# Running the last feed-forward's routed experts on token rows sorted by expert

### What is the reference?

```python
def _L1_ffn_ref(x, router_w, router_b, w1, b1, w2, b2, sw1, sb1, sw2, sb2):
    # x (4, 512, 256); router_w (256, 64); w1 (64, 256, 64); w2 (64, 64, 256)
    # sw1 (2, 256, 512); sw2 (2, 512, 256)
    xf = x.reshape(-1, d_)
    probs = softmax(xf @ router_w + router_b)
    tw, ti = top_k(probs, 8)
    tw = tw / sum(tw, axis=-1, keepdims=True)
    routed = 0
    for e in range(64):
        h = silu(xf @ w1[e] + b1[e]) @ w2[e] + b2[e]
        cw = sum(where(ti == e, tw, 0.0), axis=-1)
        routed += cw[:, None] * h
    shared = sum over 2 of silu(xf @ sw1 + sb1) @ sw2 + sb2
    return routed + shared

x = x + _L1_xattn_ref(_layernorm(x), ctx, ctx, mask, Wq, Wk, Wv, Wo, bo)
x = x + _L1_ffn_ref(_layernorm(x), ...)
```

### What does the change do?

The routed experts no longer run on all tokens. The 64 experts form 32 pairs, with 128 hidden columns a pair. The tokens form two groups (sequences 0 and 1, sequences 2 and 3). In each group every (token, chosen expert) gets a row in a DRAM table `zs2` of 95 blocks of 128 rows, in which each pair of experts begins at a new block; the normalised token rows are scattered there by indirect DMA, 8 times for each tile of 128 tokens. A loop over 190 blocks loads a block, turns it, multiplies it by the pair's first weights (copied out of a resident table by the block's owner, in one plain float32 product each, no high and low part), applies SiLU and a sign comparison that keeps the half of the hidden rows that belongs to the row's own expert, multiplies by the pair's second weights and stores the block in `ys2`. Indirect DMAs gather each token's 8 result rows, and VectorE adds them into X with the token's weights, in order. Each table has 12,160 rows of 1 KB, 12.5 MB; `x_fill` zeroes `zs2` inside the head attention. The router, the ranks, the positions and the scatter of group 0 run inside the head attention at fixed places (`SLOT` on TensorE; the `routing` functions). The feed-forward is then: shared units 0 and 1, with the router of sequences 2 and 3; the loop of 190 blocks, with the planning and scatter of group 1 in its first half and the gather and sums of group 0 in its second; shared units 2 to 7, beside the gather of group 1 and four of its eight tiles' sums, the other four after the last unit. In units 2 to 7 ScalarE, not GpSimd, makes the high part.

```diff
-G1 = E1 * H1 // 512
-GS = ES * HS // 512
+NP = E1 // 2
+XT_N = NT // 2
+NX = (XT_N * P * TOP1 + NP * (P - 1)) // P
+GXN = 2 * NX
+NXC = -(-NX // 4)
+NYX = 4
...
-        wscratch = nc.dram_tensor("wscratch", [G1 * 8, B * S], F32).ap()
+        zs2 = [nc.dram_tensor(f"zs2{g}", [NX * P, D], F32).ap() for g in range(2)]
+        ys2 = [nc.dram_tensor(f"ys2{g}", [NX * P, D], F32).ap() for g in range(2)]
...
-        GD = GS + G1
-        DU = GD * B
+        DU = ES * B
+        FIRST = 2
...
+        def x_fill(sp, g, part):
+            if g == 0 and part == 0:
+                wait_from(sp, XR["zero"], 1)
+            n0, n1 = part * 12, min(part * 12 + 12, NX)
+            sp.dma_start(zs2[g][n0 * P:n1 * P].rearrange("(n p) d -> p n d", p=P),
+                         x_zero[:, :].unsqueeze(1).to_broadcast([P, n1 - n0, D])).then_inc(XR[f"fill{g}"][0], 16)
+        def x_positions(pool, g):
+            wait_from(pool, XR["plan"], g * PL_N + PL_N)
+            wait_from(pool, XR["rank"], 2 * g + 2)
+            pool.tensor_tensor(x_rk[:, :, :], x_rk[:, :, :],
+                               x_st[:, :, :].rearrange("p n s -> p (n s)").unsqueeze(1).to_broadcast([P, XT_N, E1]), ALU.add
+                               ).then_inc(XR["pos"][0], 1)
+            wait_from(pool, XR["pos"], 2 * g + 1)
+            pool.tensor_tensor(x_rk[:, :, :], x_rk[:, :, :], x_m[:, :, :].bitcast(F32), ALU.mult).then_inc(XR["pos"][0], 1)
+        def x_places(dve, g):
+            wait_from(dve, XR["pos"], 2 * g + 2)
+            for i in range(XT_N):
+                dve.max(x_top[g][:, i, :], x_rk[:, i, :]).then_inc(XR["top"][0], 1)
+            wait_from(dve, XR["top"], (g + 1) * XT_N)
+            dve.tensor_copy(x_at[g], x_top[g]).then_inc(XR["at"][0], 1)
+        def x_scatter(pool, g, between=None):
+            wait_from(pool, XR["at"], g + 1)
+            wait_from(pool, XR[f"fill{g}"], FILLS * 16)
+            for i in range(XT_N):
+                n = g * XT_N + i
+                if i >= 2:
+                    wait_from(pool, XR[f"scat{g}{i % 2}"], i // 2 * TOP1 * 16)
+                pool.tensor_scalar(x_stage[i % 2][:, :], X[:, n, :], mv[:, n, 0:1], rs[:, n:n + 1], ALU.subtract, ALU.mult
+                                   ).then_inc(XR["staged"][0], 1)
+                wait_from(pool, XR["staged"], n + 1)
+                for k in range(TOP1):
+                    pool.indirect_dma_start(zs2[g][:, :], bass.IndirectOffsetOnAxis(ap=x_at[g][:, i, k:k + 1], axis=0),
+                                            x_stage[i % 2][:, :], None).then_inc(XR[f"scat{g}{i % 2}"][0], 16)
+                if between:
+                    between(i)
+        def x_gather(pool, g):
+            x_stored(pool, (g + 1) * NX)
+            for i in range(XT_N):
+                n = g * XT_N + i
+                wait_from(pool, XT["sum"], (n - 1) * TOP1)
+                for k in range(TOP1):
+                    pool.indirect_dma_start(x_rows(g, i)[:, k, :], None, ys2[g][:, :],
+                                            bass.IndirectOffsetOnAxis(ap=x_at[g][:, i, k:k + 1], axis=0)
+                                            ).then_inc(XT[f"rows{i % 2}"][0], 16)
+        def x_sum(dve, n, k):
+            g, i = n // XT_N, n % XT_N
+            if k == 0:
+                wait_from(dve, XT[f"rows{i % 2}"], (n // 2 + 1) * TOP1 * 16)
+                wait_from(dve, XR["wk"], g + 1)
+            wait_from(dve, XT["sum"], n * TOP1 + k)
+            dve.scalar_tensor_tensor(X[:, n, :], x_rows(g, i)[:, k, :], x_wk[g][:, i, k:k + 1], X[:, n, :], ALU.mult, ALU.add
+                                     ).then_inc(XT["sum"][0], 1)
         def d_hidden(pe, u, ms=range(4)):
...
+            if u == FIRST:
+                wait_from(pe, XT["zt"], GXN)
+                wait_from(pe, XT["silu"], GXN)
...
         def d_silu(act, u, ms=range(4)):
...
+            if u == FIRST:
+                wait_from(act, XT["sum"], XT_N * TOP1)
...
         def d_sync(sp):
...
+            for q in range(GXN):
+                c, n = chunk_at(q)
+                if n == 0 and c >= 1 and c + 2 < 2 * NXC:
+                    load_chunk(c + 2)
+                wait_from(sp, XT["y_out"], q + 1)
+                sp.dma_start(ys2[q // NX][q % NX * P:(q % NX + 1) * P], xt_y[q % NYX][:, :]).then_inc(XT[f"stored{q % NYX}"][0], 16)
...
         def d_pe(pe):
...
+            def turned(q):
+                c, n = chunk_at(q)
+                if q == 0:
+                    pe.wait_ge(DM["act"], FIRST * 4)
+                if n == 0:
+                    wait_from(pe, XT[f"zin{c % 3}"], (c // 3 + 1) * 16)
+                wait_from(pe, XT["zt"], q - 1)
                 for k in range(KD):
+                    last = pe.transpose(PS[:, q % 2, k * P:(k + 1) * P], xt_z[c % 3][:, n, k * P:(k + 1) * P], ident[:, :])
+                last.then_inc(XT["t"][0], 1)
+            def first(q):
+                wait_from(pe, XT["zt"], q + 1)
+                wait_from(pe, XT["w1c"], q + 1)
+                wait_from(pe, XT["silu"], q - 1)
+                for k in range(KD):
+                    last = pe.matmul(PS[:, 2 + q % 2, 0:P], xt_w1c[q % 3][:, k, :], xt_zt[q % 4][:, k, :], start=k == 0,
+                                     stop=k == KD - 1)
+                last.then_inc(XT["z"][0], 1)
+            pair = {}
+            def owner(q):
+                g, n = q // NX, q % NX
+                if n == 0:
+                    wait_from(pe, XR["out"], g * PIECES + 7)
+                pair[q] = pe.value_load(x_of[g][0:1, n:n + 1], min_val=0, max_val=NP - 1)
+            def second_of(q):
+                wait_from(pe, XT["h"], q + 1)
+                if q < 2:
+                    pe.wait_ge(x_done[3], FIRST * 2)
+                wait_from(pe, XT["y_out"], q - 1)
+                pe.matmul(PS[:, 4 + q % 2, 0:D], xt_h[q % 3][:, :], xt_w2[:, bass.ds(pair[q], 1), :].squeeze(1), start=True,
+                          stop=True).then_inc(XT["y"][0], 1)
...
+            d_hidden(pe, 1)
+            second(0)
+            x_logits(pe, 2, 6)
+            for j in range(2):
+                ln_turn(pe, 3, B - 1, j, 7, freed=1)
+            x_turn(pe, 2, 6)
+            second(1)
+            x_logits(pe, 3, 6)
+            x_turn(pe, 3, 6)
+            wait_from(pe, XT["tab"], 64)
+            for q in range(3):
+                turned(q)
+            for q in range(2):
+                owner(q)
+                first(q)
+            for q in range(GXN):
+                if q + 3 < GXN:
+                    turned(q + 3)
+                if q + 2 < GXN:
+                    owner(q + 2)
+                    first(q + 2)
+                second_of(q)
+                tick(q)
+            d_hidden(pe, FIRST)
+            for u in range(FIRST, DU):
+                if u < FIRST + B:
+                    turn_weights(u - FIRST)
         def d_act(act):
...
+            def turned(q):
+                wait_from(act, XT["t"], q + 1)
+                if q == 0:
+                    act.wait_ge(DM["y"], 1)
+                wait_from(act, XT["z"], q - 3)
+                act.activation(xt_zt[q % 4][:, :, :], PS[:, q % 2, 0:D].rearrange("p (k t) -> p k t", k=KD), ACT.Copy
+                               ).then_inc(XT["zt"][0], 1)
+            pair = {}
+            def weights_of(q):
+                g, n = q // NX, q % NX
+                if n == 0:
+                    wait_from(act, XR["out"], g * PIECES + 7)
+                if q == 0:
+                    wait_from(act, XT["tab"], 64)
+                    act.wait_ge(DM["h_lo"], FIRST * 4)
+                pair[q] = act.value_load(x_of[g][0:1, n:n + 1], min_val=0, max_val=NP - 1)
+                wait_from(act, XT["z"], q - 2)
+                act.activation(xt_w1c[q % 3][:, :, :], xt_w1[:, bass.ds(pair[q], 1), :, :].squeeze(1), ACT.Copy
+                               ).then_inc(XT["w1c"][0], 1)
+            def silu(q):
+                g, n = q // NX, q % NX
+                if n == 0:
+                    wait_from(act, XR["out"], g * PIECES + 8)
+                if q == 0:
+                    act.wait_ge(DM["y"], FIRST)
+                wait_from(act, XT["z"], q + 1)
+                wait_from(act, XT["h"], q - 1)
+                act.activation(xt_s[q % 2][:, :], PS[:, 2 + q % 2, 0:P], ACT.Silu, bias=x_xb[g][:, n:n + 1]
+                               ).then_inc(XT["silu"][0], 1)
...
+            for q in range(GXN):
+                if q + 3 < GXN:
+                    turned(q + 3)
+                    weights_of(q + 3)
+                if q + 2 < GXN:
+                    silu(q + 2)
+            split(1)
+            for u in range(FIRST, DU):
+                for m in range(4):
+                    d_silu(act, u, (m,))
+                    high_hidden(act, DM, memD, u, u, m, 4, DM["act"])
+                if u < FIRST + B:
+                    weights_out(u - FIRST)
         def d_pool(pool):
...
+            x_positions(pool, 1)
```

(162 more changed lines are left out.)

704 lines of the change are left out of this document (539 added, 165 removed).

### What does the profiler show before the change?

How to read it: one execution, slowest core, us unless ns; L and a number is a source line. 1 busy time by engine, 2 the same in 40 slices (tenths; PEclk the granted TensorE clock), 3 DMA queues, 4 the chain that set the end, 5 groups by cost and what they waited for, 6 DMA issues and landing times.

```text
span 1447.5 us, 27487 instructions
## 1 busy us (share of the span) xinstructions
PE 1390.0 (96%) x9946; PEld 1109.3 (77%) x9946; DVE 1019.1 (70%) x2473; ACT 781.7 (54%) x1694; POOL 290.0 (20%) x329
## 2 busy tenths in 40 slices
PE   6999998998999889999999999999999999999998
PEld 6899997884556566666666676668899999999997
DVE  7877773665657668987888877766587776677753
ACT  4566663335776567778787877773443222222221
POOL 0000001241353423300000000003233332333321
PEclk9999999998999999999999999999999999999999
DMA  9613103223565121000000000002046444544441
GB/s 343 210 55 114 53 0 106 71 95 108 176 195 171 50 62 38 31 16 19 23 29 12 16 13 9 31 1 65 0 98 150 117 126 101 124 116 127 100 105 49
DMA packets 81807, 120.35 MB, mean 83 GB/s; under 512 B 7743, under 2 KB 54149, under 8 KB 81157
## 3 DMA queue, kind: packets, MB, share of 16 engines
q1 hardware_dynamic: 78597, 110.15, 25.9%
q0 software_dynamic: 3072, 8.39, 1.8%
HBM read 99.65 MB, written 18.87 MB: 82 GB/s over the span
## 4 chain that ended last, share of the span: by engine, by line
PE 81%; DVE 10%; issue 3%; ACT 2%; POOL 1%; DMA 1%; SPq 0%; ACTq 0%; DVEq 0%; POOLq 0%
PE PS L68 17%; PE PS L70 16%; PE PS L69 16%; PE PS L2655 7%; PE PS L2627 6%; PE PS L1324 5%; PE PS L2642 3%; PE PS L2670 3%; PE PS L1340 2%; DVE a_pt L878 2%; PE PS L1218 2%; DVE c_sm L2880 1%; POOL zs L1538 1%; DVE a_c L783 1%; DVE c_pr L2889 1%
## 5 line engine op out<-in xcount | busy, mean ns | idle before, releaser
L1874 ACT ACTIVATE d_hf<-PS,C 128x512 f32<-128x512 f32 x160 | 108.4, 689 | 254.8 <-PE PS L70 252.6
L985 POOL CAST d_h<-d_hf 128x512 fp32r<-128x512 f32 x160 | 126.1, 801 | 329.3 <-DVE d_hf L2082 248.4
L2761 ACT ACTIVATE c_pt<-PS 100x512 f32<-100x512 f32 x256 | 138.7, 595 | 90.6 <-PE PS L2642 90.3
L68 PE MATMUL PS<-d_w,d_h 128*128 128x256 f32 x640 | 182.3, 285 | 1.5 <-issue 1.4
L70 PE MATMUL PS<-d_w,d_h 128*128 128x256 f32 x640 | 179.8, 281 | 0.0
L69 PE MATMUL PS<-d_w,d_h 128*128 128x256 f32 x640 | 179.8, 281 | 0.0
L2752 ACT ACTIVATE c_pr<-c_sm,c_mn 128x400 f32<-128x400 f32 x256 | 158.7, 627 | 14.5 <-DVE c_mn L2880 14.5
L2880 DVE CUSTOM_DVE_ANT_0 c_sm<-PS,c_mw 128x400 f32<-128x400 f32 x256 | 136.0, 569 | 13.8 <-PE PS L2627 12.1
L990 DVE TENSOR_TENSOR d_h<-d_hf,d_h 128x512 fp32r<-128x512 f32 x160 | 129.7, 868 | 15.9 <-POOL d_h L985 13.1
L2082 DVE TENSOR_TENSOR d_hf<-d_hf,d_wb 128x512 f32<-128x512 f32 x128 | 89.8, 709 | 71.0 <-ACT d_hf L1874 70.5
L68 PE MATMUL PS<-ZT,d_w 128*128 128x512 f32 x320 | 126.1, 394 | 1.0 <-issue 1.0
(11 more groups left out here) (307 smaller groups left out, 3128.0 us busy)
## 6 DMA issues: line engine op xcount, KB each, us to landing
d_wb<-wscratch SPq DMA_DIRECT2D x64, 512.0 KB, 7.2
a_cT<-ctxT SPq DMA_DIRECT2D x4, 1601.0 KB, 8.3
a_raw_nat<-ctx SPq DMA_DIRECT2D x4, 1536.0 KB
zs<-e_zero SPq DMA_DIRECT2D x2, 2944.0 KB, 21.5
ys<-e_y SPq DMA_DIRECT2D x46, 128.0 KB, 1.9
d_w1r<-l_w SPq DMA_DIRECT2D x10, 512.0 KB, 3.9
d_w2r<-l_w SPq DMA_DIRECT2D x10, 512.0 KB, 5.1
e_z<-zs SPq DMA_DIRECT2D x9, 512.0 KB, 4.3
```

Of the source, the lines that this page charges most:

```text
L68: pe.matmul(out, w[0], x[0], start=first, stop=False)
L985: i = eng.tensor_copy(mem["h"][b % 2][0][:, m, :], mem["hf"][:, m, :])
L2761: act.activation(c_pt[u % 2][0:KW, :, :, i * P + r * DH:i * P + (r + 1) * DH].rearrange("p h t q -> p (h t) q"), PS[0:KW, BT + r, :].rearr ...
```

### How long did it take before?

| what | value |
|---|---|
| median of 3 executions | 1450.76 us (1448.13 to 1451.6) |
| the profiled execution | 1449.28 us, its span 1447.5 us, granted clock 0.992 |
| TensorE busy | 1390.0 us (96%) |
| VectorE busy | 1019.1 us (70%) |
| ScalarE busy | 781.7 us (54%) |
| GpSimd busy | 290.0 us (20%) |
| DMA | 120.35 MB, 83 GB/s over the span |
| chain that ended last | PE 81%, DVE 10%, issue 3%, ACT 2% |

### Did it help?

The edit saved 1.1% of the run time.

The changed kernel took 1433.72 us (median of 4 executions, 1431.3 to 1435.97), the kernel before 1449.49 us (median of 4, 1448.13 to 1451.6). The ratio is 0.989, 95% interval 0.9866 to 0.9913: 15.8 us faster, where 39 us were forecast. 32 of the last feed-forward's 40 units are gone, some 355 us of TensorE's time, and little of it shows in the end.

A forecast was written before the change was run, and what follows sets the result against it. Where the change acts, TensorE was taken to bound the kernel, with ScalarE leading the new loop. The sum 1451 - 355 + 262 + 8 + 41 + 13 = 1420 us, less some 8 us, gave 1412 us, range 1372 to 1456.

The forecast's parts named there:

- the rest: router and broadcasts that leave: Last feed-forward: the router's products and weight broadcasts leave it, some 8 us less.
- The removal: Last feed-forward: 32 routed units of 72 TensorE products, 11.1 us each, go, minus 355 us.
- The loop: New loop of 190 blocks: 1.38 us a block, plus 262 us, and 8 us for filling and weight tables.
- ScalarE leads: New loop: ScalarE needs 1.26 us a block, TensorE and VectorE about 1.1 us each, so ScalarE sets the pace.
- the one allowance for all blocks: New loop: semaphores and about 200 GB/s of block traffic raise ScalarE's 1.26 us to 1.38 us a block.
- TensorE's count of instructions: New loop: five weight loads of 0.14 to 0.18 us, a register load and one wait, about 1.1 us a block.
- The attention, plus 13 us: Attention: some 30 us of VectorE and 6 us of TensorE work come in over 170 us, plus 13 us.
- The tail, 108 us from the loop's end: After the loop: units 67 us, then last addition, sums, gathers and store; 108 us in all, plus 41.
- The strongest way to slower: New loop: cross-engine handoffs or the DMA queue make a block 1.65 us, adding 51 us: 1463 us.

### Why was the prediction wrong?

The forecast was 1412 us, 39 us faster; measured were 1433.7 us, 15.8 us faster. The way was right and the time lies inside the range of 1372 to 1456 us, but of the gain there were two fifths.

The main cause of the miss of 21.7 us: two waits that the forecast didn't have. TensorE stood 9.7 us at the end of the attention for two weight casts that had been left behind the scatter on GpSimd, and in the loop it stood again and again for a late load of blocks. With the casts moved forward alone the kernel took 1421.9 us, 11.9 less; with a fourth buffer for the block loads alone 1424.1 us, 9.7 less. With both of these and four buffers instead of two for the gathered rows it took 1399.2 us. That 11.9 and 9.7 us add up to the miss so closely is partly luck: the other terms were off too, by 1 to 5 us each and both ways. The third wait, for the gather's buffers behind the last unit, the forecast had priced.

Why the gain itself is small: 355 us of TensorE-bound units were replaced by a loop of 280.5 us, another 21 us ahead of it and some 46 us behind it (113.4 us from the loop's end to the kernel's end, where the six remaining units are 67 us). The larger part of that is the price of the method as built: with all three waits taken away a block still costs 1.38 us.

| term of the sum | forecast, us | measured, us |
|---|---|---|
| the loop of 190 blocks and its filling | 262 + 8 | 280.5 |
| added in the attention | 13 | 21.2 |
| from the loop's end to the kernel's end | 108 | 113.4 |
| the rest: router and broadcasts that leave | -8 | -10, as what is left over |

- **The removal, 32 units of 11.1 us: the sum fits it.** With the table's other terms, everything from the first unit's output products on went from 457.8 to 419.7 us. No run took the units out alone.
- **The loop: mis-sized, the largest part of the miss.** The forecast let ScalarE lead at 1.26 us a block, added 0.12 us for handoffs and traffic, and took 1.38 us for every block. From the first block's second product to the last's the loop took 273.3 us, 1.45 us a block. The pieces and the middle block were well priced: ScalarE's timeline has 0.38 us of copy, 0.27 of register load, then steps of 0.32 and 0.27 us, 1.24 us in all; TensorE's free blocks take 1.10 us against 1.1; half of the blocks take 1.35 us or less. The step that failed is the one allowance for all blocks, which left two things out. Blocks at late loads: 13 blocks of 1.9 to 3.7 us, 15.3 us above the middle one, of which the fourth block buffer took away 11. And the planning of the second group on VectorE beside the first 20 blocks, which take 32.5 us, 5.5 more than 20 of the middle kind: the forecast moved this work into the loop at no price. These blocks took 30.5 to 32.6 us in every run, and no run eased that.
- **"ScalarE leads" is right for the middle block only.** With ScalarE's weight copy left out (0.6 us of its work a block) half of the blocks take 1.19 us or less, but the loop still took 265.4 us, against 269.8 to 273.3 us in three traces of the loop as it was: blocks at late loads then cost 30.9 us above the middle one. With the fourth block buffer it took 262.4 us, with both 247.5 us.
- **TensorE's count of instructions was wrong although its time was right.** The forecast had five weight loads a block. The trace has eight: each plain float32 product is issued as two instructions (x4 for the two first products, x2 for the second one). Their rows (0.35 + 0.52 + 0.30 us) overlap at the ends; back to back they make the 1.10 us of a free block. The Trainium skill, "FP8 and Floating Point Precision", section "TensorE Precision Notes", states that true float32 takes 4 passes through the array. By that page a 256-column product would be 256 x 4 / 2.4 GHz = 0.43 us, an estimate; the trace agrees, as the next block's transposes start 0.43 to 0.44 us behind the second product.
- **The attention, plus 13 us: the mechanism was right, and one wait was missed.** It was 21.2 us. The forecast counted VectorE's and TensorE's added work and not the order on GpSimd, which has little to do there: the cast of the first shared weights was left behind 64 indirect DMAs and came at 985.9 us instead of 951.7 us. TensorE stood 9.7 us and ran at a granted clock of 0.53 for 3.6 us after. With that cast inside the scatter the unit's output products started 13.6 us later than before the change, 11.7 of them within the head attention: near what was forecast for the routing work.
- **The tail, 108 us from the loop's end: right in mechanism, 113.4 measured.** With two buffers, tile 14's rows can be gathered only behind tile 12's sum, and that stands behind the last unit: this chain is there as forecast, 35.8 us from the last addition to the end. It is two buffers and not the gather's rate: with four of them the kernel took 1423.2 us and the sums ran without a pause.
- **The strongest way to slower** was a block of 1.65 us through handoffs or the DMA queue. It came in part, at 1.45 us, and more through the queue than through handoffs: the middle block stayed at 1.35 us, and late loads made most of the long ones.

Shown by runs: the cast, the row buffers and the block buffer, one by one and together, and that neither ScalarE's copy nor the block loads alone set the loop. Only argued from the traces: that the remaining 11.7 us in the attention are VectorE's and TensorE's added work, and that the slow first 20 blocks are group 1's planning; leaving out the zeroing of the tables wasn't tried. Once both limits of the loop are eased, what it still loses goes to the first 20 blocks and to waits for the stores' buffers; whether more of these buffers or less volume would help stays open.

### What carries over to other kernels?

When work moves from one bound engine to a loop over many engines, price its middle block and its late ones apart. Here the slowest engine's 1.24 us and 0.1 us more gave the middle block, and nearly all the rest lay in some 30 of 190 blocks, at late loads and beside other work. And before easing the slowest engine, ask what it will run into: here the loop gained at most 8 us without ScalarE's copy, 11 with a buffer more for the loads, and 26 with both. When an idle engine is given a long list of new work, look at what small thing stood behind it in its order: here two casts of 1 us held TensorE for 9.7 us. And a gather whose buffers are freed by the last consumer is serial at the very end; its room is worth more than its rate.

### What did the runs show of the hardware?

- Each indirect DMA of 128 rows of 1 KB costs GpSimd 0.96 us mostly and 0.30 us of issue. Its mean was 1.01 us in the attention (850 to 960 us, DMA engines 20 to 34% busy from 880 us on) and 0.97 to 0.99 us in the loop (80% busy): the busy transfers don't show in it. The block loads (512 KB) from 1000 to 1300 us landed in 4.3 to 13.0 us, median 5.1.
- A stop of TensorE of 9.7 us was followed by 3.6 us at a granted clock of 0.53. In the loop without the weight copy, where stops got longer, the mean clock from 1160 to 1290 us was 0.95, against 1.00 in the changed kernel: behind a stop of 1.7 us for a load the clock was 0.50 from 1226 to 1228 us, and the block there took 2.13 us. So a long stop costs more than its own length.
- A register load and the dynamic address behind it cost ScalarE 0.27 us a block where nothing else waits (0.30 in the mean of 159 blocks). The profile puts some two thirds of these gaps down to TensorE, which the order of the code rules out.
